# Ranking stage on one Trainium2 core: equal values within a tile counted by three long VectorE instructions a batch instead of 28 short ones

**Profile.** How to read it: one execution, slowest core, us unless ns; L and a number is a source line. 1 busy time by engine, 2 the same in 40 slices (tenths; PEclk the granted TensorE clock), 3 DMA queues, 4 the chain that set the end, 5 groups by cost and what they waited for, 6 DMA issues and landing times. The chain is left out here.

```text
span 12053.6 us, 168469 instructions
## 1 busy us (share of the span) xinstructions
PE 8168.7 (68%) x45521; PEld 5346.1 (44%) x45521; DVE 9018.9 (75%) x25590; ACT 7586.9 (63%) x12361; POOL 2309.2 (19%) x1944
## 2 busy tenths in 40 slices
PE   6666677756576667677775877765677663445887
PEld 5665455533343334344443444433344332334666
DVE  7776566659898888898988989888889885441332
ACT  5666222247797778799896999976799781221221
POOL 4556112200000000000000000000000001664455
PEclk9999766655565666566565666665566565555555
DMA  3222001100000000000000000000000002431111
GB/s 97 80 79 75 21 23 25 24 19 12 15 16 13 16 12 17 13 18 17 18 16 13 18 16 18 17 12 13 13 18 17 12 15 44 91 73 44 40 43 29
DMA packets 669945, 352.53 MB, mean 29 GB/s; under 512 B 587281, under 2 KB 605680, under 8 KB 665056
## 3 DMA queue, kind: packets, MB, share of 16 engines
q1 hardware_dynamic: 607920, 242.84, 9.5%
q0 software_dynamic: 58624, 60.72, 1.9%
q10 hardware_dynamic: 2384, 37.11, 0.8%
HBM read 200.20 MB, written 147.72 MB: 29 GB/s over the span
## 5 line engine op out<-in xcount | busy, mean ns | idle before, releaser
L1178 PE MATMUL a_psT<-a_qt,a_kt 74*122 74x366 bf16 x3456 | 1571.1, 455 | 1123.5 <-ACT a_pT L1259 734.2
L1267 ACT ACTIVATE a_junk<-a_s,a_aim 122x1097 bf16<-122x1097 f32 x1152 | 1379.4, 1209 | 742.9 <-DVE a_s L1410 742.9
L1259 ACT ACTIVATE a_pT<-a_psT 122x732 f32<-122x732 f32 (+1 forms) x1920 | 1370.5, 714 | 629.1 <-PE a_psT L1181 429.6
L1343 DVE MAX8 a_near<-a_below 122x8 f32<-122x274 f32 (+1 forms) x4608 | 1700.8, 431 | 0.1
L1181 PEld LDWEIGHTS a_psT<-a_weigh,a_drops 122*122 122x122 bf16 x10368 | 1589.6, 192 | 196.5
L1336 DVE SCALAR_TENSOR_TENSOR a_below<-a_s,a_te,a_signs 122x1097 f32<-122x1097 f32 x1152 | 1547.8, 1353 | 130.0 <-remote 129.2
L1181 PE MATMUL a_psT<-a_weigh,a_drops 122*122 122x122 bf16 x10368 | 1537.4, 275 | 0.0
L1178 PEld LDWEIGHTS a_psT<-a_qt,a_kt 74*122 74x122 bf16 x3456 | 622.2, 180 | 1837.4 <-issue 1822.6
L1194 PE MATMUL a_psO<-a_pT,a_v 122*32 122x366 f32 x6912 | 1410.5, 702 | 6.0 <-ACT a_pT L1259 6.0
L1267 ACT ACTIVATE a_signs<-a_s,a_te 122x1097 bf16<-122x1097 f32 x1152 | 1399.8, 1218 | 4.8 <-DVE a_te L1328 4.8
L1267 ACT ACTIVATE a_junk<-a_s,a_te 122x1097 bf16<-122x1097 f32 x1152 | 1389.0, 1209 | 0.0
(11 more groups left out here) (371 smaller groups left out, 15488.7 us busy)
## 6 DMA issues: line engine op xcount, KB each, us to landing
xbuf<-r_blank ACTq DMA_DIRECT2D x16, 1990.6 KB
e_xg<-xbuf SPq DMA_DIRECT2D x56, 568.8 KB
r_bc<-pr SPq DMA_DIRECT2D x16, 1372.0 KB, 7.3
a_k<-kT SPq DMA_DIRECT2D x384, 51.5 KB
a_q<-qT SPq DMA_DIRECT2D x384, 51.5 KB
a_kt<-kT SPq DMA_DIRECT2D x384, 51.5 KB
a_qt<-qT SPq DMA_DIRECT2D x384, 51.5 KB
r_xt<-in_x SPq DMA_DIRECT2D x16, 784.0 KB
```

The lines of the kernel that those rows point to most:

```text
L1178: pe.matmul(out[:, x, 0:CW], kt[q][:, u * QP:(u + 1) * QP], qt[q][:, c * CW:(c + 1) * CW], start=True, stop=False)
L1259: act.activation(pT[j % RING][:, 0:w, :], psT[(q + j) % 2][:, 0:w, 0:CW], ACT.Exp).then_inc(exped, 1)
L1267: act.activation(out[:, :], s_[:, t, :], ACT.Sign, bias=at[:, t:t + 1], scale=-1.0, accum_out=total[:, t:t + 1]).then_inc(counted[r], 1)
L1343: mx = dve.max(near[:, t, g, :], below[t % 3][:, EDGES[g]:EDGES[g + 1]])
```

**Old kernel.**

| | before |
|---|---|
| median time | 12049.52 us |
| profiled execution: time, span | 12055.32 us, 12053.6 us |
| DVE busy | 9018.9 us (75%) |
| PE busy | 8168.7 us (68%) |
| ACT busy | 7586.9 us (63%) |
| POOL busy | 2309.2 us (19%) |
| DVE busy from 100 to 1060 us (inside `rank`) | 722.45 us of 960 |
| PE, ACT, POOL busy in the same stretch | 617.28, 601.37, 551.40 us |
| granted TensorE clock in that stretch | 1.00 |

**Reference program.**

```python
BATCH, N = 16, 3136
gt = xf.mean(axis=1) @ W_gt
kproj = xf @ W_k
score = jnp.einsum('bc,bnc->bn', gt, kproj) * SCALE
probs = jax.nn.softmax(score, axis=-1)
order = jnp.argsort(-probs, axis=-1)      # stable: of equal values the earlier token is first
reserve = order[:, :KEEP_NUM]
...
```

**Modification.** The 28 fused compare-multiply-sum instructions of a batch, each on 112 x 112 values, go. In their place one instruction compares all 28 tiles with their own values (112 x 3136, after comparison 3), one multiplies the result by the triangle that keeps earlier tokens only (after comparison 6), and one sums it by tile (after comparison 8). The intermediate `r_ties` and the copy `r_below` of the triangle are bfloat16. Each of the three is waited for before VectorE goes on.

```diff
--- before.py
+++ after.py
@@ -195,6 +195,7 @@
 
 BEHIND = [0, 5, 10, 12, 13, 14, 15, 16, 17, 18]
 LAPS = 4
+TIES = [3, 6, 8]
 MARKS = 4
 
 
@@ -215,7 +216,8 @@
         prT = sb("r_prT", [NT, TP])
         bcs = [sb(f"r_bc{u}", [TP, N]) for u in range(2)]
         greater = [sb(f"r_greater{i}", [TP, N], BF16) for i in range(MARKS)]
-        junk = [sb(f"r_junk{i}", [TP, TP], BF16) for i in range(2)]
+        ties = sb("r_ties", [TP, NT, TP], BF16)
+        below = sb("r_below", [TP, TP], BF16)
         cnt = sb("r_cnt", [TP, 3, NT])
         rks = [sb(f"r_rk{u}", [TP, NT]) for u in range(2)]
         idxs = [sb(f"r_idx{u}", [TP, NT], U32) for u in range(LAPS)]
@@ -392,6 +394,7 @@
             link = Chain(dve, k.chain)
             z, kf, r, p, t, e = (ex[:, i, :] for i in range(6))
             dve.memset(cnt[:, :, :], 0.0)
+            link.then(dve.tensor_copy(below[:, :], k.lower[:, :]))
             dve.memset(minus[:, :], -1.0).then_inc(started, 1)
 
             def centre(b, u):
@@ -468,7 +471,7 @@
                 bc, rk, idx = bcs[u % 2], rks[u % 2], idxs[u]
                 dve.wait_ge(prob_in, 16 * b + 16)
                 for j in range(NT):
-                    at, to = j * TP, (j + 1) * TP
+                    at = j * TP
                     if j >= MARKS:
                         dve.wait_ge(added, (NT - 1) * b + j - MARKS + 1)
                         dve.wait_ge(row_counted, (NT - 1) * b + j - MARKS + 1)
@@ -479,9 +482,14 @@
                     else:
                         link.after(dve.tensor_scalar(greater[j % MARKS][:, at:N], bc[:, at:N], rk[:, j:j + 1], None, ALU.is_gt,
                                                      ALU.add, accum_out=cnt[:, 1, j:j + 1]), 1)
-                    link.after(dve.scalar_tensor_tensor(out=junk[j % 2][:, :], in0=bc[:, at:to], scalar=rk[:, j:j + 1],
-                                                        in1=k.lower[:, :], op0=ALU.is_equal, op1=ALU.mult,
-                                                        accum_out=cnt[:, 2, j:j + 1]), 1)
+                    if j == TIES[0]:
+                        link.then(dve.tensor_tensor(ties[:, :, :], bc[:, :].rearrange("p (j n) -> p j n", n=TP),
+                                                    rk[:, :].unsqueeze(2).to_broadcast([TP, NT, TP]), ALU.is_equal))
+                    if j == TIES[1]:
+                        link.then(dve.tensor_tensor(ties[:, :, :], ties[:, :, :],
+                                                    below[:, :].unsqueeze(1).to_broadcast([TP, NT, TP]), ALU.mult))
+                    if j == TIES[2]:
+                        link.then(dve.tensor_reduce(cnt[:, 2, :], ties[:, :, :], AX, ALU.add))
                     if more and j in BEHIND:
                         v = (u + 1) % LAPS
                         if j == BEHIND[2] and not (first and v):
```

**Effect.** Change in run time: +0.38%.

| | before | after |
|---|---|---|
| median beside each other | 12070.23 us (12 runs) | 12117.15 us (12 runs) |
| ratio, 95% interval | | 1.0038 [1.0024, 1.0053] |
| second comparison, on another occasion | 12079.76 us (19 runs) | 12135.76 us (10 runs), ratio 1.0034 [1.0016, 1.0051] |
| profiled execution: span | 12053.6 us | 12090.6 us |
| end of the ranking stage in its trace (last `r_idx`) | 1182.1 us | 1240.6 us |

The kernel is slower by 47 us, four tenths of a per cent. VectorE has 847 instructions fewer and its busy time in the page rises only from 9018.9 to 9047.3 us; neither number says what happened, the stage's end does: it is 58.5 us later.

What follows compares the result with a forecast made beforehand. VectorE's own order was taken to bound each ranking batch. Added 8.8 to 10.5 us less 4.0 and 0.6 gave 4.2 to 5.9 us in 15 batches, 63 to 89 us, pulled to 60: 12110 us, range 12035 to 12150.

Steps and rivals of the forecast that it cites:

- The price of the long instructions: Three added instructions of 3136 elements, all ahead of the part TensorE waits for: 8.8 to 10.5 us a batch.
- The wait for ScalarE: VectorE's wait in the ranking stage (8.2 us in 13 batches), which a later VectorE no longer meets: 0.6 us won a batch.
- The price of the short instructions: Each of the 28 removed instructions, listed with 327 ns, costs VectorE's stream only 0.25 us, start to start.
- What is hidden behind the last part: VectorE's work behind the part yielding the next row is hidden by that row's DRAM trip; nine removed instructions stand there.
- The count of 16 short instructions that matter: Of 28 removed, nine behind the last part and three ahead of waits don't count; about 16 do: 4.0 us a batch.
- The pause that the trace did not explain: 84.9 us over 11 batches before the gate is repeated, released by something remote; may swallow the added time, chance about 0.4.
- The other side: The pause grows with VectorE's instruction count and shrinks once some 25 a batch are gone: 11990 us; chance of faster 0.08.
- The sum of 4.2 to 5.9 us a batch: Net time added in each of 15 ranking-stage batches, 63 to 89 us in all.
- the likeliest case: The possible swallowing by the pause pulls the added time to the low end of the sum, 60 us.

**Why the prediction was right.**

The kernel got slower by 0.38% [0.24, 0.53], 47 us; a second comparison gave 0.34% [0.16, 0.51]. The forecast was 60 us slower, with a range of 15 us faster to 100 us slower. **The main cause: the three long instructions stand in VectorE's chain ahead of the part that yields the next batch's values and cost it 9.2 us a batch there, while the short ones taken out ahead of the normalisation had cost it 2.8 us.** Of the 6.4 us between them, 0.6 us is a wait for ScalarE that no longer occurs there, and about as much the account of single instructions leaves open. Laid over each other, the batches of the changed kernel reach the end of the normalisation 5.2 us later (35.4 against 30.2 us) and begin the next batch 3.7 us later (76.0 against 72.3); the ranking stage ends 58.5 us later, 55.7 us in a second pair of traces. That it is the place and not the instructions was shown by moving them: with the same three instructions after the comparisons 12 and 13, ahead of waits for TensorE, a batch took 65.7 us and the kernel 11845.3 us, a ratio of 0.9963 [0.9946, 0.998] to the kernel before, which took 11884.5 us on the same chip.

Point by point:

- **The price of the long instructions** was forecast from 2.02 us for 1792 float32 elements as 3.5 us for the compare and for the sum, and 1.8 or 3.5 us for the bfloat16 product. They took 3.42, 3.41 and 1.79 us, so the product runs at nearly twice the rate. By the Trainium skill, "VectorE: DVE Perf Modes", the perf-mode tier table, a tensor-tensor instruction reaches twice its rate where all operands are 16-bit in SBUF, and once its rate in float32, and a reduction has only the plain rate; this trace agrees on all three. The forecast left out the wait behind each, 0.2 us.
- **The wait for ScalarE** was forecast to give back 0.6 us a batch, and did: ahead of the normalisation VectorE was idle 0.6 us a batch for it, and now not at all. It wasn't removed but moved, to the last comparisons of a batch (12.2 us in 13 batches) and its end (13.8 us), where the trip of the values through DRAM hides it.
- **The price of the short instructions** was taken as 0.25 us from start to start and not as the 327 ns listed. The three comparisons from 3024 values down now follow each other at 1.65 us where they took 1.90: the 0.25 us holds.
- **What is hidden behind the last part** was right: from the start of the last part to the next batch it is 9.7 us in both kernels, though nine short instructions are gone from that stretch. The trip of the values through DRAM ends last there.
- **The count of 16 short instructions that matter** was too high. Eleven stand ahead of the normalisation. The five behind the comparisons 14 to 18 gave next to nothing. Four of them lie between the start of the scores (`r_sq`) and that of the last part, and that stretch takes 13.3 us before and 13.1 after: they had filled waits for TensorE, which grew instead, the one before the exponentials from 0.5 to 0.9 us and a new one of 0.4 us before the row is turned. The fifth stood ahead of the wait for the scores: with the scatter moved away, it was 2.3 us from the gate product to the scores in both kernels. The term was 4.0 us and came to 3.0.
- **The pause that the trace did not explain**, in which VectorE waits for a small product of TensorE, the gate, was given a chance of 0.4 to swallow the added time. It takes part of it: from the end of TensorE's gate product to the start of the scores a batch took 9.7 us before and takes 8.3 after, so of 5.3 us at the gate 3.9 are left. In the first batch, which has no scatter beside it, there is no pause, and all of 5.1 us came through. With GpSimd's scatter of the tokens held back in both kernels until that stretch was over, the pause was nearly gone and 5.2 of 5.3 us came through; with the long compare done twice, 3.5 us more in the chain made the batch 1.7 us longer, by traces from two chips. Had it been in neither kernel, the changed one would have been slower by 5.1 us in each of 15 batches, by estimate 77 us, or 0.6%.
- **The other side**, that the pause shrinks with the number of VectorE's instructions, did not occur. The pause is not a matter of count: 25 instructions fewer a batch left 6.8 us between the gate product and the part that waits for it (6.1 before).

So the mechanism and the sign were right. The sum of 4.2 to 5.9 us a batch measured 3.7: 9.2 us for the long instructions, less 3.0 for the short ones, 0.6 for the wait for ScalarE, 1.3 in the pause and some 0.6 that no single row shows. The short instructions that did not count (1.0 us too much credited to them) and the waits left out (0.6 us) would have made it more than the low end of the sum, the pause and the open 0.6 us made it less. In the likeliest case 60 us were forecast and 47 came. That 12110 us lies only 7 us from the measured 12117 is in part luck: the kernel before took 12070 us in this comparison, 21 us more than the 12049.5 us that the forecast started from, and the terms that were off, each by about 1 us a batch, cancelled.

**What to carry to other kernels.**

In a chain that runs through two engines, fewer and longer instructions are no gain in themselves: ask how many of the short ones stand where the engine would have waited anyway, and put a long one just ahead of a wait of the same size. Here the same three instructions cost 47 us after comparisons 3, 6 and 8, and after 12 and 13 gained 39 us on the same kernel, on another chip. Part of that gain was not the filled wait: a pause of 6 us vanished with it, for a reason that stays open.

To learn what a wait absorbs, lay the batches over each other from their starts and follow the difference from point to point; the busy times, here 0.3% apart, don't show it.

**What the runs showed of the hardware.**

**TensorE's semaphore updates came late in the stretch in which GpSimd issued indirect DMAs back to back and VectorE waited.** In the kernel before, TensorE's gate product ends, by the profile, at 586.80 us, and VectorE waits until 595.3. The trace's records of semaphore updates (130 is TensorE's count of rows added, 129 VectorE's of comparisons, 135 ScalarE's) show TensorE's increments arriving up to 8.4 us behind, those of the other two engines within 0.02 us (some updates have no record, so only those whose order is plain are shown):

```
586.50 matmul with increment of 130 ends     594.51 update of 130
586.80 gate product, increment of 114, ends  595.22 update of 114
588.33 matmul with increment of 130 ends     595.36 update of 130
585.14 VectorE, increment of 129, ends       585.15 update of 129
```

As the profile's matmul ends are modelled, the product itself may have been late, not only its increment; the records can't tell. The rows of GpSimd in the same stretch show one indirect DMA every 1.24 us:

```profile
587.47 0.93 POOL L382 DMA_INDIRECT xs<-r_xl,r_idx  x1 [0.30 <-issue]
588.70 0.93 POOL L382 DMA_INDIRECT xs<-r_xl,r_idx  x1 [0.30 <-issue]
589.94 0.94 POOL L382 DMA_INDIRECT xs<-r_xl,r_idx  x1 [0.30 <-issue]
```

Three things were shown: the first part of the stage, with no scatter beside it, has no such wait (0.04 to 0.1 us from gate to repetition for the first two batches' gates); holding the scatter back takes the wait from the gate to the last comparisons of a batch, 2 us at a time; and with the three long instructions moved into that stretch, so that VectorE is busy, the wait is gone though the scatter runs on. In that last kernel the update of the gate comes 0.01 us behind its product in all 16 batches. Does VectorE help there by slowing GpSimd? That can't be all: in one batch of that kernel the two indirect DMAs that began during VectorE's long sum (547.78 to 551.20 us) took 0.93 and 0.94 us, 1.23 us apart, and TensorE's increment of 549.34 us arrived 0.02 us later. So back-to-back indirect DMAs don't delay every update. Whether VectorE must be waiting besides, and what passes between GpSimd and TensorE, was not isolated.

**GpSimd's indirect DMAs stretched under some of VectorE's work.** One takes 0.93 us beside an idle VectorE and 4.85 us where the long compare falls on it (after, GpSimd's timeline). The compare runs from 589.45 to 592.87 us, so the longer one lies under most of it and under the comparison that follows:

```profile
589.95 4.85 POOL L384 DMA_INDIRECT xs<-r_xl,r_idx  x1 [0.30 <-issue]
...
626.49 0.93 POOL L384 DMA_INDIRECT xs<-r_xl,r_idx  x1 [0.30 <-issue]
```

Beside the long sum, from 604.34 to 607.75 us, those that began then still took 0.93 and 0.94 us. The Trainium skill, "SBUF — State Buffer", section "SBUF: two separate sides", says that VectorE and GpSimd share a pair of ports, which an instruction of VectorE in a two-port mode, or with two inputs in SBUF, takes for its whole length, the latter only against a GpSimd instruction that reads SBUF. The trace agrees in that the DMA instruction is up to five times longer beside the compare, which has two inputs, and no longer beside the sum, which has one; that the ports are the reason was not shown. Over a batch it matters little: the scatter ends 1.7 us later than before.
